# A four-layer attention and expert kernel: layer 2's attention is scored in pairs of 64-row tiles, with its statistics first and another order of work; layer 3 keeps the sums of scores and sides in PSUM

### Which function is being tuned?

```python
x = x + L2_xattn(layernorm(x), ctx, ctx)     # 16 heads of 64 columns
qh, kh, vh = heads(q @ Wq), heads(k @ Wk), heads(v @ Wv)     # 256 -> 16 * 64
scores = einsum('bhqd,bhkd->bhqk', qh, kh) / sqrt(64)
out = einsum('bhqk,bhkd->bhqd', softmax(scores), vh)         # -> rows x 1024
return out @ Wo                                              # 1024 -> 256
```

```python
scores = einsum('bhtd,bhsd->bhts', q, k) * scale + attn_mask
scores = where(pad, -inf, scores) + side + side
```

### Which lines change?

**L2x** gets a function of its own, `deep_attention_phase` (lines 748 to 1078 of the changed kernel), in place of `attention_phase`, which is gone.

- No keys are masked. ACT scales the keys by 0.125 while it empties them, and `score(b, k)` makes the scores of one half of the heads at once: for each of four tiles two matmuls, one with rows 0 to 63 and one with rows 64 to 127, 128 columns each, into two PSUM banks `S[:, 0]` and `S[:, 1]`. That is 16 passes for two groups of four heads.
- The statistics of all 32 batches are made ahead of the loop, as in L3x. The memset of `v` is gone.
- The four groups `g` of a batch have tiles of their own for probabilities and turned probabilities. The list of each engine is a `work(r)` for rounds r = -3 to 32: it finishes batch r, works on the probabilities of r+1, projects and scores r+2, and normalizes and turns the rows of r+3.
- Sums of heads are made in two pieces of 16 passes instead of four of 8.

```diff
-                for t, tile in enumerate(tiles):
-                    m = (u * UH + t * n_side) % VAR
-                    mm = pe.matmul(S[:, u % SR, t * n_side:(t + 1) * n_side, :], qT[:, b.slot, tile, :],
-                                   kms[b.slot][:, m:m + n_side, tile, :], start=True, stop=True)
-                mm.then_inc(scored, 1)
+                for t in range(BT):
+                    tile = k * BT + t
+                    for a in range(2):
+                        half = slice(a * dh, (a + 1) * dh)
+                        mm = pe.matmul(S[:, a, t, :], qT[half, b.slot, tile, :], kT[half, b.slot, tile, :], start=True, stop=True)
+                mm.then_inc(scored, 1)
...
-                for m in range(POOLED, VAR):
-                    pool.tensor_scalar(kms[b.slot][:, m, k * BT:(k + 1) * BT, :], kT[:, k * BT:(k + 1) * BT, :], pick[:, m:m + 1], 1.0,
-                                       ALU.mult, ALU.mult).then_inc(km_ready, 1)
...
+                act.activation(dst, banks.at(chunk).rearrange("p (a b) -> p a b", a=BT), ACT.Copy,
+                               scale=0.125 if name == "k" else 1.0).then_inc(banks.emptied(chunk), 1)
...
+    tables = [uses([("k0", 2), ("q0", 2), ("v0", 2), ("xT", 3)]), uses([("k1", 2), ("q1", 2), ("v1", 2), ("proj", 0)])]
...
+            def work(r):
+                b, nxt, far = r, r.plus(1), r.plus(2)
+                now, ahead, keys = holds(r, 0), holds(r, 1), holds(r, 2)
+                if ahead:
+                    score(nxt, 1)
+                if now:
+                    turn_probs(b, 3)
+                if keys:
+                    project(far, "k", 0)
+                    project(far, "k", 1)
+                if ahead:
+                    turn_probs(nxt, 0)
+                    turn_probs(nxt, 1)
+                if now:
+                    sum_heads(b, 1)
+                if keys:
+                    project(far, "q", 0)
+                    project(far, "q", 1)
+                    project(far, "v", 0)
+                    score(far, 0)
+                    project(far, "v", 1)
+                if ahead:
+                    turn_probs(nxt, 2)
+                    sum_heads(nxt, 0)
+                if holds(r, 3):
+                    turn_rows(r.plus(3))
+                if now:
+                    project_out(b)
```

```diff
-                    dve.scalar_tensor_tensor(out=p[:, s, :, :].rearrange("p (t a) k -> p t (a k)", t=2), in0=group(sm[b.slot], s), scalar=2.0,
-                                             in1=scores.rearrange("p (t a) k -> p t (a k)", t=2), op0=ALU.mult,
+                    halves = scores.rearrange("p (t a) k -> p t (a k)", t=2)
+                    dve.scalar_tensor_tensor(out=halves, in0=group(sm[b.slot], s), scalar=2.0, in1=halves, op0=ALU.mult,
                                              op1=ALU.add).then_inc(side_added, 1)
                     dve.wait_ge(side_added, b.n * (NG - ADDED) + g + 1)
-                    scores = p[:, s, :, :]
```

More of the change, by code:

```diff
@@ L745, in _, with deep_attention_phase, holds, later @@
             dve.wait_ge(banks.emptied("proj"), banks.until_emptied("proj", Turn(0, BATCH - 1)))
[L748 to L773, removed]
-    w, c = sh.params(phase), sh.const
[L775 to L785, removed]
+def deep_attention_phase(nc, sh, phase, next_phase):
+    dh, NT, BT, UH, NG = 64, 8, 4, 4, 4
+    w, c = sh.params(phase), sh.const
+    FIRST, LAST = 1, BATCH - 3
+    def holds(r, k):
+        return not isinstance(r.n, int) or 0 <= r.n + k < BATCH
+    def later(b, k=0):
+        return not isinstance(b.n, int) or b.n > k
+    def uses(order):
+        rounds = lambda a, z: [(n, r + k) for r in range(a, z) for n, k in order if 0 <= r + k < BATCH]
+        return rounds(-3, FIRST), [(n, FIRST + k) for n, k in order], rounds(LAST, BATCH + 1), LAST - FIRST
+    tables = [uses([("k0", 2), ("q0", 2), ("v0", 2), ("xT", 3)]), uses([("k1", 2), ("q1", 2), ("v1", 2), ("proj", 0)])]
+    def rounds(eng, work):
+        for r in range(-3, FIRST):
+            work(Turn(0, r))
+        with eng.Fori(0, (LAST - FIRST) // 2) as i:
+            for k in range(2):
+                work(Turn(i, FIRST + k))
+        for r in range(LAST, BATCH + 1):
+            work(Turn(0, r))
     with ExitStack() as ctx:
         core = Core(nc, ctx, phase)
-        norm = Norm(core, 2)
-        xn = core.sb("xn", [P, 2, D])
+        norm = Norm(core, BATCH)
+        xn = core.sb("xn", [P, D])
         xnT = core.sb("xnT", [P, KT, P])
@@ L821, in attention_phase @@
         ctx_loaded = [core.sem(f"ctx{s}_loaded") for s in range(2)]
[L822 to L829, removed]
+        (xn_ready, scored, centered, exped, divided, turned, turned_out, summed, normed, norm_step, max_step, sum_step, recip_step) = (
+            core.sem(s) for s in (
+                "xn_ready", "scored", "centered", "exped", "probs_divided", "probs_turned", "probsT_ready", "heads_summed",
+                "heads_out", "norm_step", "max_step", "row_sums", "recip_step"))
@@ L1130, in project_out @@
                 mm.then_inc(banks.filled("proj"), 1)
-            sh.wait_params(pe, phase)
-            start = Turn(0, 0)
-            turn_rows(start)
-            for k in range(NB):
-                project(start, "k", k)
-                project(start, "q", k)
-            project(start, "v", 0)
-            turn_rows(start.plus(1))
-            if not small:
-                project(start, "v", 1)
-            for k in range(NB):
-                pe.wait_ge(banks.emptied(f"v{k}"), banks.until_emptied(f"v{k}", start))
@@ L1301, in key_bound @@
+            steps = Steps(dve, norm_step, 0)
+            for j in range(BATCH):
+                last = dve.bn_stats(norm.stats[:, j, :], sh.x[:, j, :])
+            steps.link(last)
+            norm.finish(dve, steps)
+            rounds(dve, work)
+            dve.wait_ge(banks.emptied("proj"), banks.until_emptied("proj", Turn(0, BATCH - 1)))
 def key_bound(nc, sh, w, kT, norm):
```

508 lines of the change are left out of this document (149 added, 359 removed).

### What did one profiled run look like?

The page is one execution under the profiler, slowest core; times in us unless marked ns, Lnnn a source line. Parts: engine busy times, 40 slices in busy tenths (PEclk is TensorE's granted clock), DMA queues, the critical chain, the costliest instruction groups (busy, mean ns, idle before and its releaser), DMA issues. The chain is left out here.

```text
span 3961.8 us, 76804 instructions
## 1 busy us (share of the span) xinstructions
PE 3062.7 (77%) x24013; PEld 2175.7 (55%) x24014; DVE 2408.4 (61%) x5342; ACT 1653.8 (42%) x2763; POOL 1324.8 (33%) x1445
## 2 busy tenths in 40 slices
PE   5996999999799932995199999997555688842990
PEld 4884222232288731995177777775333566631980
DVE  5886666565355561444755555556998788861662
ACT  3774898889444400331033333332444466500110
POOL 1111555555134317002322322222000677615005
PEclk9998999999899965998599999998777899965995
DMA  2002444444120042222200000000000433232224
GB/s 93 15 16 63 115 128 118 123 120 125 60 114 16 11 156 85 70 70 80 92 6 5 5 5 5 5 6 16 1 0 0 166 107 107 72 113 90 91 89 127
DMA packets 179988, 266.55 MB, mean 67 GB/s; under 512 B 22544, under 2 KB 129424, under 8 KB 173712
## 3 DMA queue, kind: packets, MB, share of 16 engines
q1 hardware_dynamic: 167424, 230.87, 18.5%
q0 software_dynamic: 12432, 34.10, 2.7%
HBM read 194.62 MB, written 61.87 MB: 65 GB/s over the span
## 5 line engine op out<-in xcount | busy, mean ns | idle before, releaser
L2404 ACT ACTIVATE params<-L0f_Z,params 128x1024 f32<-128x1024 f32 x512 | 532.9, 1114 | 92.8 <-PE L0f_Z L2461 92.7
L2380 POOL TENSOR_TENSOR L0f_mixed<-L0f_mixed,L0f_gated 128x512 f32<-128x512 f32 x240 | 322.7, 1345 | 304.7 <-DVE L0f_gated L2626 303.3
L2461 PE MATMUL L0f_Z<-params,L0f_w_stacked 128*128 128x512 f16 x1024 | 298.6, 390 | 41.0 <-ACT params L2404 23.3
L2626 DVE SCALAR_TENSOR_TENSOR L0f_gated<-L0f_O,params 128x512 f32<-128x512 f32 x240 | 180.0, 750 | 222.2 <-PE L0f_O L2470 198.2
L2470 PE MATMUL L0f_O<-params 128*32 128x512 f32 x2048 | 275.7, 611 | 0.5 <-ACT params L2404 0.5
L906 POOL TENSOR_TENSOR L2x_probs<-L2x_probs,L2x_recip_den 128x512 f32<-128x512 f32 x129 | 134.1, 1039 | 416.8 <-DVE L2x_recip_den L1245 414.4
L2461 PEld LDWEIGHTS L0f_Z<-params,L0f_w_stacked 128*128 128x128 f16 x1024 | 70.8, 98 | 297.2 <-ACT params L2404 258.0
L2090 ACT ACTIVATE L1ftiles_hidden<-L1ftiles_H,L1ftiles_b_tile 128x128 f32<-128x128 f32 x292 | 83.5, 369 | 305.9 <-PE L1ftiles_H L2113 305.9
L963 ACT ACTIVATE L2x_kT<-L2x_gen 128x512 f32<-128x512 f32 x66 | 39.4, 597 | 408.9 <-PE L2x_gen L1058 408.9
L1225 DVE TENSOR_REDUCE L2x_row_max<-L2x_S 128x4 f32<-128x512 f32 x130 | 90.0, 692 | 130.7 <-PE L2x_S L1078 128.3
L2209 POOL DMA_INDIRECT L1fcombine_gathered<-rows_out_dram,L1f_slots x64 | 61.9, 967 | 283.3 <-PEq L2191 259.6
(11 more groups left out here) (514 smaller groups left out, 7824.3 us busy)
## 6 DMA issues: line engine op xcount, KB each, us to landing
params<-gates_dram SPq DMA_DIRECT2D x512, 128.0 KB, 3.1
params<-side_dram SPq DMA_DIRECT2D x32, 1024.0 KB, 5.0
rows_in_dram<-L1froute_zero SPq DMA_DIRECT2D x2, 4864.0 KB, 23.6
L1ftiles_rows<-rows_in_dram SPq DMA_DIRECT2D x76, 128.0 KB, 2.0
rows_in_dram<-L3froute_zero SPq DMA_DIRECT2D x2, 4864.0 KB, 22.9
L3ftiles_rows<-rows_in_dram SPq DMA_DIRECT2D x76, 128.0 KB, 2.0
rows_out_dram<-L1ftiles_outputs SPq DMA_DIRECT2D x72, 128.0 KB, 1.7
rows_out_dram<-L3ftiles_outputs SPq DMA_DIRECT2D x72, 128.0 KB, 1.7
```

The source lines that it names most:

```text
L2380: pool.tensor_tensor(acc[:, b.slot, m % KT, :], acc[:, b.slot, m % KT, :], tmp[:, m % 2, :], ALU.add).then_inc(mixed, 1)
L2404: act.activation(hid[:, n % 4, :, :], Z[:, n % 2, :, :], ACT.Gelu, bias=w["b1"][:, n // 4:n // 4 + 1]).then_inc(hid_ready, 1)
L2461: mm = pe.matmul(Z[:, n % 2, s, :], w1s[:, e, :], stack[:, b.slot, t, 2 * half + s, :], start=True, stop=True)
L2626: dve.scalar_tensor_tensor(out=out, in0=O[:, m % 2, :], scalar=w["b2"][:, e:e + 1], in1=gb[:, e % AHEAD, m % KT, :], op0=ALU.add, op1=ALU. ...
```

### How fast was the old version?

| what | us |
|---|---|
| median of 3 runs (lowest to highest) | 3977.69 (3977.16 to 3977.91) |
| the profiled execution | 3963.58 |
| its span in the trace | 3961.8 |
| PE busy in it | 3062.7 (77%) |
| DVE busy in it | 2408.4 (61%) |
| ACT busy in it | 1653.8 (42%) |
| POOL busy in it | 1324.8 (33%) |

### What did the forecast say?

PE was taken to bound L2x, and DVE with the way through PE to bound L3x. Gains of 96.7 us in L2x and 31.3 in L3x sum to 128.0, taking 3977.7 to 3850 us, range 3826 to 3886.

### What happened to the run time?

Faster: a run takes 2.9% less time than it did.

The changed kernel takes 3860.5 us in the median (3859.5 to 3863.8, 4 runs), where the kernel before took 3977.6 beside it: 0.971 of the time (95% interval 0.969 to 0.972), 117.1 us less. The forecast was 3850 in a range of 3826 to 3886, a gain of 128.0.

What follows compares the result with a forecast made beforehand.

Steps and rivals of the forecast that it cites:

- The bound: PE bounds L2x, busy 712.9 of 741.8 us; in L3x DVE's part plus 3.44 us through PE sets the turn.
- Scores: L2x: four score pieces of 0.87 us become two of 1.09, 2.18 for 3.48 us a turn.
- the sum of the turn: L2x: the pieces of a new turn on PE add up to 20.75 us, ends 20.4 and 21.3.
- Start, fill, drain: L2x: PE starts 16.1 us into the phase, in place of 5.87; fill and drain take 16 us, ends 8 and 28.
- ends of turn and fill: L2x: turn between 20.4 and 21.3 us, fill and drain between 8 and 28; source of the forecast's own range, 3832 to 3872.
- rival 1: L2x: late ACT copies of keys or queries make PE wait, margin under 1 us; 32 us, total 3882, chance 0.13.
- rival 2: L2x: 64-row halves do not run beside each other, sixteen passes cost 1.76 us; 43 us, total 3893, chance 0.04.
- the 43 of the text: L2x: us lost if sixteen passes cost 0.67 us more, twice in each of 32 turns.
- L3x: Subtraction reading scores from PSUM falls from 1017 to 691 ns, addition and maximum unchanged; gain 31.3 us, 0.98 a turn.
- Rivals 3 and 4: L3x: dearer PSUM reads, 15.7 us back, 3866, chance 0.04; addition into PSUM as costly as slow subtraction, 3881, chance 0.05.
- rival 5: L2x: TensorE's clock falls to its lower level in part of the turn; slower, 4071 at clock 0.75, chance 0.04.

Runs made afterwards that it cites:

- run with all 128 rows: Changed kernel, but each L2x score matmul takes all 128 rows of a tile instead of 64, still sixteen passes: 3890.8 us.
- run with the halves one after the other: Changed kernel, but an L2x score piece makes the four matmuls of rows 0 to 63 first, then those of rows 64 to 127: 3896.5 us.
- layer 2's part alone: Changed kernel with L2x in the new form but L3x's `center` as in the kernel before: 3886.1 us.
- early statistics: Changed kernel, but L2x measures only four batches ahead; the other 28 are measured in round -2, their roots made in round -1: 3853.1 us.

### Why the prediction came out as it did

**The bound, right.** PE bound L2x, and every us taken off its pieces came off the turn; the loop has no wait left. DVE with the way through PE bound L3x: the idle time before its first addition stayed (0.68 and 0.76 us) and is now put down to PE's scores, not to POOL.

**Scores, right in the piece, too small around it.** 1.09 for the piece, from L1x's row. The term that was off is the sum of the turn: 20.75 forecast, 20.93 measured, 32 x 0.18 = 5.8 us, nearly all of the 6.2 by which L2x was missed. I had taken each neighbour at one time, whatever stands beside it. In after's round the output projection is 3.55 in place of 3.45, the transpositions 0.49 + 0.96 + 0.53 = 1.98 in place of 1.76, the turned rows 0.28 in place of 0.22; the sums, 1.03 and 1.02, were cheaper than my 1.09 each, and the key pair 0.06 cheaper. The run with all 128 rows undoes only a part: the output projection (3.46) and the transposition behind the scores (0.44 for 0.49), 0.14 us together, which go with the row form of the scores. The transpositions ahead of the sums (0.96 and 0.53) and the turned rows behind them (0.27) stay as long there. These stand beside the sums of heads, whose form in the rows is 128*64 where theirs is 128*128, and before's trace shows the same (columns as in the earlier trace rows):

```profile
2309.94 1.03 PE L1078 MATMUL L2x_S<-params,L2x_qT 128*128 128x256 f32 x4
2310.90 0.66 PE L1107 MATMUL L2x_O<-L2x_probsT,L2x_v_ones 128*64 128x128 f32 x8
2311.49 0.66 PE L1088 MATMUL L2x_PT<-const_sb,L2x_probs 128*128 128x128 f32 x4
2311.98 0.38 PE L1040 MATMUL L2x_gen<-const_sb,L2x_xn 128*128 128x128 f32 x2
```

Scores ahead of sums took 0.96 here and not 0.87, and the transposition behind them 0.49 and not 0.44. That it is their 64-column form that costs this is not tested.

**Start, fill, drain, right.** 16.4 for the start (16.1 forecast). Left for fill and drain are 703.1 - 16.4 - 669.8 - 0.8 = 16.1 us (16 forecast). The 16 was chosen between ends of 8 and 28, so that it came out is partly luck, and it was not tested by itself. The prediction's ends of turn and fill add up to 3831 to 3880, not to 3832 to 3872; the result lies in both.

**Waits and ACT's order (rival 1), did not happen.** The margin behind the second key copy was 1.1 us, and PE did not wait.

**Halves not beside each other (rival 2), did not happen**, and the run with the halves one after the other shows its price: 36 us in the whole, 38 in L2x, near the 43 of the text.

**L3x, right in size; the reason was missing.** 30.1 for 31.3 us. The addition is 689 ns and not 681 (its mean in before, by the lines of L3x), the maximum 689 and not 686: 96 x 0.011 = 1.1 us, nearly all that is missing. The text only had "where an operand lies in PSUM the rows show no price"; the reason for 1017 is an addition of POOL beside two SBUF sources, and the subtraction from PSUM has only one, the row maxima. Rivals 3 and 4 fell with these rows: reads from PSUM cost 689 and 691, the addition into PSUM 689.

**The clock (rival 5), did not happen** in the loop (1.00).

**What no term had.** The two stages give 120.0, the medians 117.1. The nearest stage to fill this is L0f, 2.9 us longer in after's profile and 3 us in both profiles of after, and in layer 2's part alone, than in the four profiles without layer 2's part. It is not layer 2's part as such that does it: with early statistics, which has it too, L0f took 649.8. The rest of the 10.9 us between forecast and result is 6.8 in L2x by the table's stages and 1.2 in L3x.

### What carries over to other kernels?

Price a piece that runs in another row form by its neighbours too: start-to-start times are of a pair, so look at what stands beside a row before using its price. Here two changed pieces cost 0.34 us around themselves while they saved 1.38. Alternate the halves in the list, since the same passes sorted by half gained next to nothing. Where an elementwise operation on DVE with two SBUF operands runs beside busy GpSimd work, keep one operand in PSUM if it is there anyway, and compare two profiles stage by stage before subtracting their totals.

### What did the runs show that was not expected?

The normalization of a row block in L2x, one SBUF source with two per-row operands, takes 1.19 us in after's loop, where it took 0.41 ahead of the loop. Its row and POOL's:

```profile
2326.46 1.19 DVE L1009 TENSOR_SCALAR L2x_xn<-x_sb,L2x_ln_mean_var,L2x_ln_root 128x256 f32 x1
```

```profile
2326.46 1.04 POOL L833 TENSOR_TENSOR L2x_probs<-L2x_probs,L2x_recip_den 128x512 f32<-128x512 f32 x1 [3.70 <-DVE L2x_recip_den L1040]
```

Both begin at 2326.46: DVE starts under POOL's division and ends 0.15 us after it. Over the loop's 28 it is 1.14 in the mean; in before's loop it was 0.41. One SBUF source may thus not always keep DVE clear of POOL; no experiment here isolates it. In L2x nothing waits for it, and a phase bound by DVE was not tried.

L0f differs between programs that hold the same code for it: 649.8 us with early statistics, 652.7 to 653.1 in the four profiles with the old L2x, 654.0 to 656.0 in the others, and the same within 0.4 in repeated profiles of one program. In its first 49 us, counted from its start in each program, the granted clock was 0.91 in five profiles, the four with the old L2x and early statistics, and 0.88 in the other seven. Before's second profile and after's (columns as in the earlier trace rows):

```profile
371.30:420.30 49.00, 44.69 (x242) 15.26 (x242) 33.62 (x75) 35.77 (x34) 18.70 (x15) 0.91 0.47 127
```

```profile
372.80:421.80 49.00, 44.59 (x236) 15.52 (x239) 32.58 (x74) 34.23 (x33) 17.28 (x14) 0.88 0.44 122
```

Why the clock differs there is open; no run was made for it.
